# Graph layer on one core: source blocks in pairs on half the output partitions each

### What does this kernel compute?

```python
msg = concat([h[src], h[dst]], axis=1) @ WM + bM
s       = segment_sum(msg, dst)          # sum
mean_sq = segment_sum(msg * msg, dst) / deg
mx, mn  = segment_max(msg, dst), segment_min(msg, dst)
mean = s / deg;  var = relu(mean_sq - mean * mean);  std = sqrt(var)
agg = concat([mean, mx, mn, std, var, s], axis=1)          # then scaled by the degree, dense weights,
h = relu(batchnorm(leaky_relu(batchnorm(...) @ Wmix) + h)) + h   # batch norm, and the next layer
```

### Which lines change?

- Weights of a block are now T and its square only (no -T). A block's product goes to 64 output partitions; two blocks share a bank, one on each half of the partitions, and four blocks (a "quad") share two banks. Three such pairs of banks are a ring.
- VectorE takes the maximum over a quad in one instruction (964 columns). Then TensorE adds, by one more matmul per block, twice the blank value to every destination without a source (`flips`: -2^126 becomes +2^126), and VectorE takes the minimum of the same banks.
- The matmuls of `sums` are split in two halves of 64 output partitions too.
- At the end of a chunk the two halves are folded; ScalarE copies them across partitions (`cross_halves`), VectorE merges them (`merge_halves`).
- The mask of the left-over columns is made once; ScalarE multiplies each gathered column by it (`mask_group`) into a ring of three groups, and VectorE adds the sum six blocks after the maximum and minimum instead of two.
- `accL` is written to HBM in five plain transfers, in the order of the lists, instead of 50 scatters; 50 gathers by rank read it back.
- The dense results are reloaded to other places of the memory that `split` left free, in groups of other sizes.

```diff
-BLOCK_W = 9 * D // 2
+BLOCK_W = 3 * D
 RING = 5
+QUAD, QUADS = 4, -(-TILES // 4)
+NQ = NCH * QUADS
+QRING = 3
+BLANK = 2.0 ** 126
...
 AHEAD = 12
+SUM_LAG = 6
+GM_RING = 3
...
+SHARES = [(40, 50), (30, 40), (20, 30), (10, 20), (0, 10)]
...
-            nc.vector.memset(blank_row[:, 0:2 * D], -HUGE)
-            nc.vector.memset(blank_row[:, 2 * D:3 * 2 * D], 0.0)
+            nc.vector.memset(blank_row[:, 0:D], -BLANK)
+            nc.vector.memset(blank_row[:, D:3 * 2 * D], 0.0)
...
+            nc.vector.tensor_scalar(flip_w[:, :], onesf[:, 0:D], ident[:, NP:NP + 1], 2.0 * BLANK, ALU.mult, ALU.mult).then_inc(S["dve_c"], 1)
...
# ScalarE
+                def cross_halves(c):
+                    wait(act, "st_m", (l * NCH + c) * 16 + 16)
+                    wait(act, "folded", l * NCH + c + 1)
+                    nc.scalar.copy(stM[0:D, :], FX[D:2 * D, :])
+                    nc.scalar.copy(stM[D:2 * D, :], FN[0:D, :]).then_inc(S["crossed"], 1)
...
+                def mask_group(g):
+                    r, t, w = COL_GROUPS[g]
+                    b = g % RING_G
+                    n = l * NG + g
+                    wait(act, col_g[b], l * (16 * SLOT_COLS[b]) + SEARCHED[b] + 16 * sum(w for _, _, w in COL_GROUPS[b:g + 1:RING_G]))
+                    wait(act, "joined", n + 1 + RING_G - GM_RING)
+                    for k in range(w):
+                        m = FIRST[r] + t + k
+                        ins = nc.scalar.activation(masked_rows[:, g % GM_RING * GC + k, :], ring[:, b * GC + k, :], ACT.Copy,
+                                                   scale=masks[:, m:m + 1])
+                    ins.then_inc(S["masked"], 1)
...
+                for c in range(NCH):
+                    if c > 0:
+                        evacuate(c - 1)
+                        cross_halves(c - 1)
+                    if c == 1:
+                        store_chunk(0)
+                        clear_sums()
+                        load_weights(l)
+                        act.wait_ge(S["listed"], 4)
+                    groups = [g for g in range(NG) if group_at(g) // TILES == c]
+                    for n, g in enumerate(groups):
+                        if c > 1 and n == 3:
+                            store_chunk(c - 1)
+                        mask_group(g)
+                    if c > 1 and len(groups) <= 3:
+                        store_chunk(c - 1)
...
# GpSimd
-                def scatter(t, signal):
-                    nc.gpsimd.indirect_dma_start(left, bass.IndirectOffsetOnAxis(ap=lists[:, t * PAY + D:t * PAY + D + 1], axis=0),
-                                                 acc3[:, t, :], None).then_inc(S[signal], 16)
+                def write(share, signal):
+                    t0, t1 = SHARES[share]
+                    nc.gpsimd.dma_start(left3[:, t0:t1, :], acc3[:, t0:t1, :]).then_inc(S[signal], 16)
...
-                    wait(pool, "g_ready", l * (NCH * TILES) + first + fetched * (last - first) // STATIC - AHEAD)
+                    wait(pool, "g_ready", l * NQ + quad_of(group_at(g) - AHEAD))
...
-                for g in range(5):
+                wait(pool, "lf_sc", (l + 1) * (16 * len(SHARES)))
+                for j in range(HALF):
                     for a in range(2):
-                        nc.gpsimd.dma_start(Lv[0:NP, a, 5 * g:5 * g + 5, :],
-                                            left3[:, a * HALF + 5 * g:a * HALF + 5 * g + 5, :]).then_inc(l_ld[g], 16)
+                        i = a * HALF + j
+                        nc.gpsimd.indirect_dma_start(Lv[:, a, j, :], None, left,
+                                                     bass.IndirectOffsetOnAxis(ap=rank_i[:, i:i + 1], axis=0)).then_inc(l_ld[j // 5], 16)
...
# VectorE
-                def greatest(n, k, first=False):
-                    wait_at(dve, "g_ready", n + k + 1)
-                    wait_at(dve, "g_used", n + k + RING - 1)
-                    if first:
-                        nc.vector.tensor_copy(accM[k % 2], G[k % RING][:, 0:CH]).then_inc(S["g_used"], 1)
+                def greatest(n, i):
+                    got, top, _ = quad(i)
+                    wait_at(dve, "g_ready", n + i + 1)
+                    wait_at(dve, "g_top", n + i + 1)
+                    if i == 0:
+                        nc.vector.tensor_copy(top, got).then_inc(S["g_top"], 1)
                     else:
-                        nc.vector.tensor_tensor(accM[k % 2], accM[k % 2], G[k % RING][:, 0:CH], ALU.max).then_inc(S["g_used"], 1)
+                        nc.vector.tensor_tensor(top, top, got, ALU.max).then_inc(S["g_top"], 1)
+                def least_of(n, i):
+                    got, _, low = quad(i)
+                    wait_at(dve, "g_flip", n + i + 1)
+                    wait_at(dve, "g_used", n + i + QRING + 1)
+                    if i == 0:
+                        nc.vector.tensor_copy(low, got).then_inc(S["g_used"], 1)
+                    else:
+                        nc.vector.tensor_tensor(low, low, got, ALU.min).then_inc(S["g_used"], 1)
                 def close_chunk(c):
-                    nc.vector.tensor_tensor(stM, accM[0], accM[1], ALU.max).then_inc(S["m_staged"], 1)
+                    nc.vector.tensor_tensor(FX, TOPS[:, 0, :], TOPS[:, 1, :], ALU.max)
+                    wait(dve, "g_used", (l * NCH + c + 1) * QUADS + QRING + 1)
+                    nc.vector.tensor_tensor(FN, LOWS[:, 0, :], LOWS[:, 1, :], ALU.min).then_inc(S["folded"], 1)
+                def merge_halves(c):
+                    wait(dve, "crossed", l * NCH + c + 1)
+                    nc.vector.tensor_tensor(stM[0:D, :], FX[0:D, :], stM[0:D, :], ALU.max)
+                    nc.vector.tensor_tensor(stM[D:2 * D, :], FN[D:2 * D, :], stM[D:2 * D, :], ALU.min).then_inc(S["m_staged"], 1)
...
-                    elif part == 1:
-                        wait_at(dve, "tops", n + 2)
-                        nc.vector.scalar_tensor_tensor(got, bcast(CNT[:, t:t + w].unsqueeze(2), [P, w, 2 * D]), float(r), got,
-                                                       ALU.is_gt, ALU.mult).then_inc(S["masked"], 1)
                     else:
...
-                        nc.vector.tensor_tensor(acc[:, :, 0:2 * D], acc[:, :, 0:2 * D], got, ALU.add).then_inc(S["joined"], 1)
+                        nc.vector.tensor_tensor(acc[:, :, 0:2 * D], acc[:, :, 0:2 * D], masked_rows[:, g % GM_RING * GC:g % GM_RING * GC + w, :],
+                                                ALU.add).then_inc(S["joined"], 1)
...
+                            if i == 0 and (c or not numbers):
+                                wait(dve, "folded", l * NCH + c)
+                            greatest(n, i)
...
+                            for g, part in due.get(at // 2, []):
                                 column_group(g, part)
+                            if i > 0:
+                                least_of(n, i - 1)
+                            if i < QUADS - 1:
+                                for g, part in due.get(at // 2 + 1, []):
+                                    column_group(g, part)
+                            if i == 2 and c > 0:
+                                merge_halves(c - 1)
...
# TensorE
-                    def products(k):
-                        for q in range(3):
-                            ins = nc.tensor.matmul(G[k % RING][:, 0:CH], split[0:NP + 1, ORDER[k], q, 0:2 * D], columns_of(k, NP + 1),
-                                                   start=q == 0, stop=q == 2)
-                        ins.then_inc(S["g_ready"], 1)
+                    def half(k):
+                        return slice(D * (k % 2), D * (k % 2) + D)
+                    def products(i):
...
+                        wait_at(pe, "g_used", n + i + (1 if i < QRING else 2 if i < QUADS - 1 else -8))
+                        for k0 in steps_of(i)[::2]:
+                            for q in range(3):
+                                for k in (k0, k0 + 1):
+                                    ins = nc.tensor.matmul(pair_bank(i, k)[half(k), 0:CH], split[0:NP + 1, k, q, 0:D], columns_of(k, NP + 1),
+                                                           start=q == 0, stop=q == 2)
+                        ins.then_inc(S["g_ready"], 1)
-                    def sums(k):
-                        for q in range(3):
-                            ins = nc.tensor.matmul(SB[:, 0:CH], split[0:NP, ORDER[k], q, D:3 * D], columns_of(k, NP),
-                                                   start=k == 0 and q == 0, stop=k == TILES - 1 and q == 2)
+                    def flips(i):
+                        wait_at(pe, "g_top", n + i + 2)
+                        for k in steps_of(i):
+                            ins = nc.tensor.matmul(pair_bank(i, k)[half(k), 0:CH], flip_w[0:NP + 1, :], columns_of(k, NP + 1),
+                                                   start=False, stop=True, skip_group_check=True)
+                        ins.then_inc(S["g_flip"], 1)
+                    def sums(i):
...
```

(74 more changed lines are left out.)

215 lines of the change are left out of this document (107 added, 108 removed).

### Where does the old version spend its time?

How to read it: one execution, slowest core, us unless ns; L and a number is a source line. 1 busy time by engine, 2 the same in 40 slices (tenths; PEclk the granted TensorE clock), 3 DMA queues, 4 the chain that set the end, 5 groups by cost and what they waited for, 6 DMA issues and landing times.

```text
span 4922.0 us, 69789 instructions
## 1 busy us (share of the span) xinstructions
PE 3970.1 (81%) x19240; PEld 2017.2 (41%) x19240; DVE 3435.5 (70%) x7809; ACT 509.6 (10%) x1496; POOL 2246.7 (46%) x2241
## 2 busy tenths in 40 slices
PE   0165988888888999988887989988897999888896
PEld 0022434333356444433365434333366444333355
DVE  5795788777667777666567767666667777666666
ACT  4211000000024000000024000000024000000024
POOL 6204666666400566666400456666500465666500
PEclk9987999998999999999899999998899999998898
DMA  6005888777751444444441444444451444444450
GB/s 172 9 15 155 224 216 218 205 212 196 216 171 52 134 137 132 137 129 127 143 137 53 128 128 134 136 127 131 134 159 37 136 131 136 132 128 126 127 178 27
DMA packets 302958, 667.80 MB, mean 136 GB/s; under 512 B 82191, under 2 KB 180677, under 8 KB 302435
## 3 DMA queue, kind: packets, MB, share of 16 engines
q1 hardware_dynamic: 188676, 419.32, 29.4%
q0 software_dynamic: 81280, 191.65, 14.6%
q10 hardware_dynamic: 32732, 54.15, 3.3%
HBM read 517.17 MB, written 151.72 MB: 136 GB/s over the span
## 4 chain that ended last, share of the span: by engine, by line
PE 55%; another core or an unknown queue 20%; DVE 12%; issue 8%; ACT 2%; POOL 2%; DMA 1%; ACTq 1%; DVEq 0%; SPq 0%; POOLq 0%
PE bank L1660 26%; PE bank L1667 23%; PE bank L1744 3%; DVE scr L1292 2%; POOL accL L769 1%; PE bank L1732 1%; DVE RE L1102 1%; DMA RE<-vd 1%; DVE rows L1350 1%; DVE accL L1058 1%; DVE accL L1355 1%; POOL accL L761 1%; DVE accL L1059 1%; PE bank L1642 1%
## 5 line engine op out<-in xcount | busy, mean ns | idle before, releaser
L1660 PE MATMUL bank<-RE,split 126*128 126x482 bf16 x7800 | 2095.7, 379 | 430.6 <-DVE scr L1292 327.4
L818 POOL DMA_INDIRECT rows<-table,lists x1828 | 1838.7, 1006 | 1323.1 <-issue 644.9
L1292 DVE TENSOR_TENSOR scr<-scr,bank 128x482 f32<-128x482 f32 x2496 | 1598.3, 651 | 1135.6 <-PE bank L1660 630.5
L1667 PE MATMUL bank<-RE,split 125*128 125x482 bf16 x7800 | 2095.0, 378 | 83.0 <-ACT scr L568 63.0
L1660 PEld LDWEIGHTS bank<-RE,split 126*128 126x128 bf16 x7800 | 753.8, 99 | 1395.5 <-DVE scr L1292 450.3
L1667 PEld LDWEIGHTS bank<-RE,split 125*128 125x128 bf16 x7800 | 776.3, 100 | 979.1 <-issue 125.5
L568 ACT COPY scr<-bank 128x482 f32<-128x482 f32 x52 | 29.2, 561 | 3804.4 <-PE bank L1667 1718.2
L1355 DVE TENSOR_TENSOR accL<-accL,rows 128x384 f32<-128x384 f32 (+2 forms) x664 | 343.9, 518 | 0.0
L1350 DVE SCALAR_TENSOR_TENSOR rows<-CNT,rows 128x384 f32<-128x384 f32 (+2 forms) x664 | 343.6, 517 | 0.0
L796 POOL MEMSET accL<- 128x3328 f32 x4 | 11.5, 2871 | 694.3 <-DVE split L1281 693.2
L807 POOL DMA_INDIRECT left<-accL,lists x200 | 205.9, 1029 | 119.4 <-DVE accL L1355 60.0
(11 more groups left out here) (272 smaller groups left out, 2374.7 us busy)
## 6 DMA issues: line engine op xcount, KB each, us to landing
RE<-ohd SPq DMA_DIRECT2D x395, 593.1 KB
RE<-vd SPq DMA_DIRECT2D x130, 593.1 KB
ohd<-RE SPq DMA_DIRECT2D x130, 593.1 KB
rows<-table,lists POOLq DMA_INDIRECT x1828
dense_d<-scr ACTq DMA_DIRECT2D x104, 241.0 KB
accL<-left POOLq DMA_DIRECT2D x40, 625.0 KB, 22.2
split<-dense_d ACTq DMA_DIRECT2D x16, 750.0 KB, 8.3
table<-accL SPq DMA_DIRECT2D x36, 250.0 KB
```

What stands on the lines that cost most here:

```text
L818: nc.gpsimd.indirect_dma_start(ring[:, b * GC + k, :], None, table, bass.IndirectOffsetOnAxis(ap=lists[:, c:c + 1], axis=0)).then_inc(col_ ...
L1292: nc.vector.tensor_tensor(accM[k % 2], accM[k % 2], G[k % RING][:, 0:CH], ALU.max).then_inc(S["g_used"], 1)
L1660: ins = nc.tensor.matmul(G[k % RING][:, 0:CH], split[0:NP + 1, ORDER[k], q, 0:2 * D], columns_of(k, NP + 1), start=q == 0, stop=q == 2)
L1667: ins = nc.tensor.matmul(SB[:, 0:CH], split[0:NP, ORDER[k], q, D:3 * D], columns_of(k, NP), start=k == 0 and q == 0, stop=k == TILES - 1 a ...
```

### How fast was the old version?

| | |
|---|---|
| median of 3 runs | 4919.63 us (4887.86 to 4927.74) |
| profiled execution, its own time | 4923.75 us |
| its span in the trace | 4922.0 us |
| TensorE matmul busy | 3970.1 us (81%) |
| TensorE weight load busy | 2017.2 us (41%) |
| VectorE busy | 3435.5 us (70%) |
| GpSimd busy | 2246.7 us (46%) |
| ScalarE busy | 509.6 us (10%) |
| granted TensorE clock, mean | 0.927 |

### What was expected?

GpSimd's gathers were to set the pace: 660 us for 524 blocks, 128 for the other 126, 25 opening and closing, about 815 against 955 a layer. Four layers save 560, less 30: 4920 - 530 = 4390 us, range 4120 to 4680.

### Did it help?

New time over old: 1.084, so slower.

The changed kernel takes 5322.01 us (median of 10 runs, 5296.69 to 5333.58) against 4905.54 us before (10 runs): 1.084 times, 95% interval 1.081 to 1.086. It is slower by 8.4%. The profiled execution took 5333.48 us, span 5331.7 us.

A forecast was written before the change was run, and what follows sets the result against it.

The forecast's parts named there:

- matmuls on the two halves of the output partitions run side by side: TensorE's dense stage: a block costs five slots of 0.204 us, 1.02 us; 661 us a layer, 133 us less.
- The rival named in the prediction: TensorE's halves do not overlap: ten slots of 0.204 us, 1326 us a layer, about 6400 us; slower given 0.15.
- VectorE's work would not grow: Dense stage: the 86 us mask pass goes, two 964-column passes cost no more than four of 482; some 30 us return.
- the pace of the 524 blocks with left-over work: Dense stage: GpSimd sets it with 571 us of gathers, 1.09 us a block; with waits about 660 us.
- VectorE's 119.7 us of "remote" waits in a layer: Dense stage of the kernel before: read as VectorE waiting 119.7 us for what GpSimd's gathers and scatters bring.
- the 50 gathers by rank hide behind the last blocks: End of a layer's dense stage: the gathers take 63 us, hidden behind the last 64 blocks (65 us).
- the gather waits would merely stay: Span of 524 blocks: ring slots come free later, sums six blocks after use instead of two, while blocks go faster.

### Why was the prediction wrong?

The main cause: while GpSimd issues indirect gathers back to back, TensorE's instructions come at steps of about 0.70 us, and the change gave TensorE 20 instructions (matmuls and weight loads) a block in 1.02 us where it had 12 in 1.22 us. Such stalls, without any wait, are 1015 us of the changed kernel and 31 us of the kernel before. With plain transfers of as many bytes in place of the gathers, at the same places (of other rows, so that this part of the result is left out), the changed kernel took 4229.73 us in one run, 0.875 of the kernel before; and the kernel before, with each matmul cut into two halves and nothing else changed, rose to 1.059 of its time. Both ends of the cause are shown: without indirect gathers in the chunks the dense stream costs nothing there, and without the denser stream the gathers bring hardly any stalls of this kind.

- That matmuls on the two halves of the output partitions run side by side was right. Six matmuls of half width take 0.61 us, and a chunk of 50 blocks takes 51 us where no gather disturbs it, as the 1.02 us a block said. The rival named in the prediction (no overlap, 6400 us) was not the danger.
- That VectorE's work would not grow was right: its passes over 964 columns take 1.11 us, two for four blocks, against four of 0.65 us.
- The step that failed is the pace of the 524 blocks with left-over work. The prediction took it from GpSimd alone (457 gathers at 1.25 us, 1.09 us a block) plus waits, 660 us in all, and read each engine's issue rate as its own affair. The gathers do issue 1.25 us apart when GpSimd is free. But the 524 blocks took 850 to 860 us in every layer, about 1.6 us a block: TensorE stalls during the rows of gathers, VectorE waits for TensorE, the ring of gathered rows comes free late, and GpSimd then has a new row to catch up. Its wait for the ring is 224 us in one layer. With plain transfers in place of the gathers, where that chain does not arise, the same blocks took 552 us in the later layers; GpSimd's own issue of the gathers, 571 us, would by itself account for about 20 us of the difference (an estimate).
- The sign of it stood in the trace of the kernel before and was misread. VectorE's 119.7 us of "remote" waits in a layer were taken for waits for what the gathers bring. They are waits for TensorE: the semaphore is incremented by TensorE's matmuls alone, and the increment is recorded several us after the matmul's start. Over all four layers such waits are 444 us before, 1254 us after, and 252 us with plain transfers in place of the gathers. So TensorE was not independent of the gathers even before; what the change added are the stalls between its own instructions.
- The clock, which the prediction left out, makes it worse. The granted clock stands at the half level (1.2 of 2.4 GHz) for 1453 us of the changed kernel, 718 us before, and 600 us with plain transfers. In the second layer's last chunk it fell at 2597 us, when TensorE had come down to one to three matmuls at a time, and stayed there until 2662 us; the matmuls in it take 0.40 us a pair in place of 0.204. The half-clock time goes with TensorE's stalls and waits taken together, not with the stalls alone: with the matmuls of the kernel before cut in halves the stalls rose to 642 us, the waits fell from 555 to 153 us, and the half-clock time was 731 us.
- That the 50 gathers by rank hide behind the last blocks was wrong. In one uninterrupted row they hold TensorE's signal back, so that VectorE, and through it TensorE, is idle for about 50 us of the last chunk, which took 113 us in place of 61. With the scatter by node back, that chunk took 60 us, but the chunks before it gave the gain back (1.096 of the kernel before in all): 50 indirect transfers have their price in either place.
- The masks on ScalarE were taken as free, since ScalarE was idle, and of the later sum the prediction expected that the gather waits would merely stay. With the masks on VectorE again and the sum two blocks earlier the kernel took 1.050 of the time before, 3.1% less than as changed. With the sums in whole matmuls again, 14 instructions a block, it took 1.049; there each change between 64 and 128 columns costs about 0.11 us, some 145 us in all. Neither alone brings back the 8.4%. Whether the two add was not tried.

What stays open is by which path an indirect gather holds TensorE up. The plain transfers differ in two things, the issue on GpSimd (0.54 against 0.98 us each) and the neighbouring in place of scattered rows, and no run here parts them. Nor is it shown what sets the size of the stalls at a given pace of instructions: at about 20 a us they are 642 us in the kernel before with its matmuls in halves and 1015 us in the changed one. A refill of TensorE's instructions is not seen as the path: the trace has packets of 16384 bytes on an instruction queue whose number goes with that of TensorE's instructions (58 before, 77 with the matmuls of before in halves, 70 after), but in the second layer none between 1783 and 2729 us, where most of that layer's stalls lie. The Trainium skill, "Runtime: NRT & Kernel Launch", section "Instruction fetch mechanics", says that code is fetched in blocks of 16 KiB over a queue of the sequencer's own; the trace agrees in the size. A second instruction queue moved packets of 8192 bytes through that time, but about as many in the kernel before (212 against 228 in all). All times here are of executions that the profiler recorded; whether its recording has a part in the stalls no run shows.

### What carries over to other kernels?

Before cutting matmuls into halves to save slots, count the instructions per us that result and look at what GpSimd does at that time: an instruction stream with little slack pays for every row of indirect gathers beside it, though the page shows no wait. Where only some matmuls are cut, add the price of changing the width. Read idle time put down to "issue" on the engine that sets the pace as a resource of its own; one run with the gathers replaced by plain transfers of the same size tells what it is worth, less what GpSimd saves by their shorter issue. Where the profile ends a wait in "remote", look up who increments that semaphore before calling it a transfer. Engines whose issue rates are summed up one by one can still hold each other up.

### What did the runs show of the hardware that was not expected?

- Instructions of TensorE at steps of 0.70 us, one to six matmuls at a time, beside rows of indirect gathers: 1237 intervals in the changed kernel, most of them 0.69 to 0.75 or about 1.4 us long.
- Beside indirect gathers TensorE's semaphore increments come late: 7.9 us in one row of gathers of the second layer (matmul started at 1999.56, increment at 2007.43), 59 us in the row of 50 gathers by rank. There VectorE started 46 us after the last matmul of the next four blocks had started too, and 6 us after the last gather was issued. What held the signal, or whether the matmuls themselves ended late, is not shown.
- Changing between matmuls of 64 and of 128 columns and back cost 0.22 us (4.30 in place of 4.08 us for four blocks, undisturbed).
- A GpSimd transfer of 128 neighbouring rows took 0.54 us to issue, an indirect one of 128 rows 0.98 us.
